# Grouped attention: f16 products of halves for q, k and v, and three-stage units of two heads

## The edit

Three things are changed together.

- Grouped attention's weights are loaded in six chunks of 128 x 2048 (v, k, four of q), and each is split in self-attention's block into an f16 high half (ScalarE) and an f16 low half (VectorE). The activations are split too. Each f32 product of the v, k and q projections becomes three f16 products. The scale of 1/1024 goes into the cos and sin tables and into the copy of v.
- Grouped attention's units get the form of self-attention's: the two heads of a unit are of two groups, their keys stand in partitions 0 to 63 and 64 to 127 of a plain array (no block-diagonal one and no memset), the probabilities are scaled by GpSimd, a third of the copies of the transposed ones is on ScalarE and the rest on VectorE, and the transposes come two units after the scores.
- Self-attention's value projection is divided into its four blocks, which stand in the first four steps of its unit loop, each behind that step's transposes.

```diff
+WCHUNKS = 2 + FH * FD // E
...
+    V_BANK = [7, 5, 7, 7]
...
+            for k in range(WCHUNKS):
+                dve.wait_ge(m.gqa_hi_done, k + 1)
+                dve.scalar_tensor_tensor(g.w_lo[k][:, :], g.w_raw[k][:, :], W_SCALE, g.w_hi[k][:, :], ALU.mult, ALU.subtract).then_inc(m.gqa_lo_done, 1)
             dve.wait_ge(loaded, 16 * m.n_self_loads)
             for o in range(EC):
                 dve.wait_ge(proj_in_psum, o + 1)
                 dve.tensor_scalar(r.qT[:, o, :], ps[:, 4 + o, :], r.bq[:, o:o + 1], AD ** -0.5, ALU.add, ALU.mult).then_inc(qv_ready, 1)
-            for o in range(EC):
-                dve.wait_ge(proj_in_psum, 2 * EC + o + 1)
-                dve.tensor_tensor(r.v[:, o, :], ps[:, 4 + o, :], r.bv[:, :], ALU.add).then_inc(qv_ready, 1)
+
+            def store_values(i):
+                dve.wait_ge(proj_in_psum, 2 * EC + i + 1)
+                dve.tensor_tensor(r.v[:, i, :], ps[:, V_BANK[i], :], r.bv[:, :], ALU.add).then_inc(qv_ready, 1)
...
+                if 0 <= n - 1 < QT:
+                    store_values(n - 1)
...
+            for k in range(WCHUNKS):
+                act.wait_ge(m.gqa_w_in[k // 2], 32)
+                if k >= 2:
+                    act.wait_ge(m.gqa_lo_done, k - 1)
+                act.activation(g.w_hi[k][:, :], g.w_raw[k][:, :], ACT.Copy, scale=W_SCALE).then_inc(m.gqa_hi_done, 1)
...
-            for i in range(QT):
-                pe.wait_ge(qv_ready, i + 1)
+            def values(i):
+                pe.wait_ge(qv_ready, EC + (i if i >= 2 else 0))
                 for c in range(EC):
-                    last = pe.matmul(ps[:, 4 + i, :], r.hT[:, c, i * P:(i + 1) * P], r.wv[:, c, :], start=c == 0, stop=c == EC - 1)
+                    last = pe.matmul(ps[:, V_BANK[i], :], r.hT[:, c, i * P:(i + 1) * P], r.wv[:, c, :], start=c == 0, stop=c == EC - 1)
                 last.then_inc(proj_in_psum, 1)
             pe.wait_ge(k_ready, EC)
-            pe.wait_ge(qv_ready, 2 * EC)
+            pe.wait_ge(qv_ready, EC)
...
+                pe.wait_ge(qv_ready, EC + QT)
...
+                if 0 <= n < QT:
+                    values(n)
...
-                if c < 0:
-
-                    dst = r.roped[:, n % 2, :].rearrange("p (g e k) -> p g e k", g=FKV, e=2)
-                    for e in range(2):
-                        last = pool.tensor_tensor(dst[:, :, e, :], a.rearrange("p (g k) -> p g k", g=FKV),
-                                                  b.rearrange("p (g k) -> p g k", g=FKV), ALU.add)
-                else:
-                    last = pool.tensor_tensor(r.roped[:, n % 2, 0:E], a, b, ALU.add)
-                last.then_inc(roped, 1)
+                pool.tensor_tensor(r.roped[:, n % 2, :], a, b, ALU.add).then_inc(roped, 1)
+            for n in range(N):
+                pool.wait_ge(recip_ready, n + 1)
+                for t, (at, w) in enumerate(((0, S), (S, P))):
+                    p = r.p[:, n % 3, :, at:at + w]
+                    last = pool.tensor_tensor(p, p, spread(r.recip[:, n % 2, 2 * t:2 * t + 2], 2, w), ALU.mult)
+                last.then_inc(probs_ready, 1)
...
+            def low_half(i):
+                dve.wait_ge(hhi_ready, i + 1)
+                at = slice(i * P, (i + 1) * P)
+                dve.tensor_tensor(r.hT_lo[:, :, at], r.hT[:, :, at], r.hT_hi[:, :, at], ALU.subtract).then_inc(hlo_ready, 1)
...
+                if i >= 1:
+                    low_half(i - 1)
+            low_half(QT - 1)
...
+                for e in range(2):
+                    dve.tensor_tensor(r.s[:, n % 2, e, :], ps[:, (2 * n + e) % 3, 0:W], r.mask[:, :], ALU.add).then_inc(masked_done, 1)
+                dve.wait_ge(masked_done, 2 * n + 2)
+                dve.tensor_reduce(r.negmax[:, n % 2, 0:2], r.s[:, n % 2, :, 0:S], AX.X, ALU.max, negate=True)
+                dve.tensor_reduce(r.negmax[:, n % 2, 2:4], r.s[:, n % 2, :, S:W], AX.X, ALU.max, negate=True).then_inc(negmax_done, 1)
+
+            def invert_sums(n):
                 dve.wait_ge(exp_done, n + 1)
-                if n >= 1:
-                    dve.wait_ge(probs_ready, n)
-                own.mark(dve.reciprocal(r.recip[:, :], r.sums[:, n % 2, :]))
-                own.wait(dve)
-                p1 = r.p[:, n % 2, 0:W1].rearrange("p (e k) -> p e k", e=2)
-                p0 = r.p[:, n % 2, W1:W1 + W0].rearrange("p (e k) -> p e k", e=2)
-                dve.tensor_tensor(p1, p1, spread(r.recip[:, 0:2], 2, S), ALU.mult)
-                dve.tensor_tensor(p0, p0, spread(r.recip[:, 2:4], 2, P), ALU.mult).then_inc(probs_ready, 1)
-
-            mask_and_max(0)
-            for n in range(len(units)):
-                if n + 1 < len(units):
-                    mask_and_max(n + 1)
-                normalise(n)
+                if n >= 2:
+                    dve.wait_ge(probs_ready, n - 1)
+                dve.reciprocal(r.recip[:, n % 2, :], r.sums[:, n % 2, :]).then_inc(recip_ready, 1)
+
+            def columns(n):
+                dve.wait_ge(pT_in_psum, n + 1)
+                if n >= 4:
+                    dve.wait_ge(av_done, n - 3)
+                bank = 3 + 2 * (n % 2)
+                dve.tensor_copy(r.pT[:, n % 4, :], ps[:, bank:bank + 2, :].rearrange("p a b -> p (a b)")[:, 0:2 * W]).then_inc(pT_ready, 1)
+
+            for n in range(N + 3):
+                if valid(n - 3) and not on_act(n - 3):
+                    columns(n - 3)
+                if valid(n):
+                    mask_and_max(n)
+                if valid(n - 1):
+                    invert_sums(n - 1)
...
+                act.wait_ge(hT_ready, i + 1)
+                at = slice(i * P, (i + 1) * P)
+                act.activation(r.hT_hi[:, :, at], r.hT[:, :, at], ACT.Copy).then_inc(hhi_ready, 1)
...
+            for n in range(N + 3):
+                if valid(n):
+                    exponent(n)
+                if valid(n - 2) and on_act(n - 2):
+                    columns(n - 2)
+                if valid(n - 3):
+                    store_heads(n - 3)
...
+            def three_products(bank, i, k):
                 for c in range(EC):
-                    last = pe.matmul(ps[:, 4 + i, :], r.hT[:, c, i * P:(i + 1) * P], r.wv[:, c, :], start=c == 0, stop=c == EC - 1)
-                last.then_inc(v_in_psum, 1)
+                    x_hi, x_lo = r.hT_hi[:, c, i * P:(i + 1) * P], r.hT_lo[:, c, i * P:(i + 1) * P]
+                    w_hi, w_lo = r.w_hi[k][:, c * E:(c + 1) * E], r.w_lo[k][:, c * E:(c + 1) * E]
+                    pe.matmul(ps[:, bank, :], x_hi, w_hi, start=c == 0, stop=False)
+                    pe.matmul(ps[:, bank, :], x_hi, w_lo, start=False, stop=False)
+                    last = pe.matmul(ps[:, bank, :], x_lo, w_hi, start=False, stop=c == EC - 1)
+                return last
+
+            for i in range(QT):
+                pe.wait_ge(hlo_ready, i + 1)
+                three_products(4 + i, i, 0).then_inc(v_in_psum, 1)
 
             def project(n):
                 i, c = ropes[n]
                 if n >= 4:
                     pe.wait_ge(rot_done, n - 3)
-                for k in range(EC):
-                    w = r.wk[:, k, :] if c < 0 else r.wq[:, k, c * E:(c + 1) * E]
-                    last = pe.matmul(ps[:, n % 4, :], r.hT[:, k, i * P:(i + 1) * P], w, start=k == 0, stop=k == EC - 1)
-                last.then_inc(proj_in_psum, 1)
+                three_products(n % 4, i, 2 + c).then_inc(proj_in_psum, 1)
...
+                for q0, k1, at in ((P, S, 0), (0, P, S)):
+                    for e in range(2):
+                        rows = slice(FD * e, FD * e + FD)
+                        last = pe.matmul(ps[:, (2 * n + e) % 3, at:at + k1], r.qT[rows, hp, b * S + q0:b * S + q0 + P],
+                                         r.kT[rows, hp // FG, b * S:b * S + k1], start=True, stop=True)
+                last.then_inc(scores_done, 1)
...
+                if n >= 1:
+                    pe.wait_ge(oT_ready, n)
+                for e in range(2):
+                    rows, g = slice(FD * e, FD * e + FD), 2 * (hp // FG) + e
+                    pe.matmul(ps[rows, 7, 0:S], r.v[:, 2 * b, g * FD:(g + 1) * FD], r.pT[:, n % 4, e * S:(e + 1) * S],
+                              start=True, stop=False, tile_position=(0, FD * e), skip_group_check=True)
+                for e in range(2):
+                    rows, g = slice(FD * e, FD * e + FD), 2 * (hp // FG) + e
+                    last = pe.matmul(ps[rows, 7, P:S], r.v[:, 2 * b + 1, g * FD:(g + 1) * FD], r.pT[:, n % 4, 2 * S + e * P:2 * S + (e + 1) * P],
+                                     start=False, stop=True, tile_position=(0, FD * e), skip_group_check=True)
+                last.then_inc(av_done, 1)
...
+            for n in range(N + 3):
+                if valid(n + 1):
+                    scores(n + 1)
+                if valid(n - 2):
+                    transposes(n - 2)
+                if valid(n - 3):
+                    weigh_values(n - 3)
...
```

(126 more changed lines are left out.)

55 lines of the change are left out of this document (18 added, 37 removed).

## The program it belongs to

```python
def _L0_attn_ref(x, Wq, bq, Wk, bk, Wv, bv, Wo, bo):        # B, S, E = 2, 256, 512; H, D = 16, 32
    ...
    scores = jnp.einsum('bhqd,bhkd->bhqk', q, k) / math.sqrt(D)
    scores = jnp.where(causal[None, None], -jnp.inf, scores) + _alibi_bias(S)[None]
    probs = jax.nn.softmax(scores, axis=-1)
    out = jnp.einsum('bhqk,bhkd->bhqd', probs, v)
    return out.transpose(0, 2, 1, 3).reshape(B, S, E) @ Wo.T + bo

def _L0_ffn_ref(x, ln_w, ff_ln_w, wq, wk, wv, wo, wg, w1, w3, w2):
    h = _rms(x, ln_w)
    q = (h @ wq).reshape(B, S, 32, 64)
    k = (h @ wk).reshape(B, S, 8, 64)
    v = (h @ wv).reshape(B, S, 8, 64)
    q, k = _rope(q, k)
    k, v = jnp.repeat(k, 4, axis=2), jnp.repeat(v, 4, axis=2)
    scores = jnp.einsum('bqhd,bkhd->bhqk', q, k) / np.float32(np.sqrt(64))
    scores = jnp.where(causal[None, None], scores, jnp.float32(-1e+30))
    attn = jax.nn.softmax(scores, -1)
    o = jnp.einsum('bhqk,bkhd->bqhd', attn, v).reshape(B, S, 2048)
    x = x + o @ wo
    ...   # router, experts

x = x + cross_attention(layernorm(x), ctx)
x = x + _L0_attn_ref(layernorm(x), ...)
x = x + _L0_ffn_ref(layernorm(x), ...)
```

## Where the time went without the edit

| | |
|---|---|
| median of 3 runs | 1627.47 us (1618.81 to 1642.88) |
| the profiled execution | 1625.22 us, span 1623.4 us, mean granted clock 0.966 |
| busy over the span | TensorE 93%, VectorE 61%, ScalarE 68%, GpSimd 38% |
| self-attention's q and k projections | from about 861 to 889 us of the span |
| self-attention's value projection (L676) | from about 889 to 903 us |
| self-attention's 16 units | from about 904 to 968 us |
| grouped v projection and 20 rope steps | from about 1001 to 1093 us |
| grouped attention's 32 units | from about 1094 to 1214 us |
| splits of the expert weights, 128 x 2048 | L1133 ScalarE 1906 ns, L1207 VectorE 2287 ns |
| VectorE in a self-attention unit, one instruction | L579 544 ns (two), L582 686, L583 409, L589 169, L596 955 (two units in three) |
| VectorE in a rope step | L821 692 ns, L822 414, L823 414; GpSimd L791 1264 |

### One profiled run, no edit

How to read it: one execution, slowest core, us unless ns; L and a number is a source line. 1 busy time by engine, 2 the same in 40 slices (tenths; PEclk the granted TensorE clock), 3 DMA queues, 4 the chain that set the end, 5 groups by cost and what they waited for, 6 DMA issues and landing times. The chain is left out here.

```text
span 1623.4 us, 36665 instructions
## 1 busy us (share of the span) xinstructions
PE 1512.0 (93%) x14882; PEld 880.5 (54%) x14882; DVE 990.2 (61%) x1792; ACT 1096.3 (68%) x1655; POOL 614.5 (38%) x282
## 2 busy tenths in 40 slices
PE   4899999999999999999978777999999699999997
PEld 2455555555555555554544443444544488888885
DVE  5655555555555555655542465338870489989885
ACT  3588888888888888888860351227880277888785
POOL 1455555555555555555520240330000201146564
PEclk9899999999999999999998788999999799999999
DMA  3111111111411111111012002000010469999996
GB/s 129 46 47 43 44 47 42 46 47 41 175 47 41 46 47 41 46 47 40 28 66 104 1 1 104 0 1 1 1 52 0 173 233 322 362 320 341 334 339 176
DMA packets 35880, 163.29 MB, mean 101 GB/s; under 512 B 4481, under 2 KB 4865, under 8 KB 26369
## 3 DMA queue, kind: packets, MB, share of 16 engines
q1 hardware_dynamic: 26928, 105.63, 18.7%
q0 software_dynamic: 8784, 55.32, 10.5%
HBM read 151.49 MB, written 9.44 MB: 99 GB/s over the span
## 5 line engine op out<-in xcount | busy, mean ns | idle before, releaser
L338 ACT ACTIVATE probs<-ps 128x1024 f32<-128x1024 f32 x512 | 495.9, 1025 | 125.6 <-PE ps L467 125.6
L359 POOL TENSOR_TENSOR krstd<-kvar,neg_half 128x16 f32<-128x16 f32 x128 | 417.9, 3265 | 397.2 <-DVE kvar L374 397.2
L482 PE MATMUL ps<-probs,v 128*17 128x256 f32 x4096 | 245.7, 380 | 0.0
L441 PE MATMUL ps<-w_hi,ctx_hi 128*128 128x512 f16 x512 | 196.6, 384 | 5.3 <-DVE ctx_lo L365 2.8
L443 PE MATMUL ps<-w_hi,ctx_lo 128*128 128x512 f16 x512 | 195.2, 381 | 0.0
L442 PE MATMUL ps<-w_lo,ctx_hi 128*128 128x512 f16 x512 | 195.2, 381 | 0.0
L1379 PE MATMUL ps<-mo_blockT,mo_w_hi 128*128 128x128 f16 x992 | 167.7, 219 | 1.1 <-ACT mo_blockT L1145 1.1
L1381 PE MATMUL ps<-mo_blockT,mo_w_lo 128*128 128x128 f16 x992 | 167.7, 219 | 0.0
L1380 PE MATMUL ps<-mo_blockT,mo_w_hi 128*128 128x128 f16 x992 | 167.7, 219 | 0.0
L482 PEld LDWEIGHTS ps<-probs,v 128*17 128x17 f32 x4096 | 107.2, 97 | 103.5 <-DVE v L385 25.1
L467 PE MATMUL ps<-q,kT 64*128 64x256 f16 x2048 | 157.3, 272 | 4.9 <-ACT probs L338 4.7
(11 more groups left out here) (246 smaller groups left out, 2717.9 us busy)
## 6 DMA issues: line engine op xcount, KB each, us to landing
ctx_raw<-in_ctx SPq DMA_DIRECT2D x128, 256.0 KB, 2.6
mo_w_raw<-in_experts SPq DMA_DIRECT2D x16, 2048.0 KB, 9.0
mo_w_raw<-in_experts SPq DMA_DIRECT2D x16, 1024.0 KB, 8.8
ga_wq<-in_ffn_wq SPq DMA_DIRECT2D x1, 4096.0 KB, 16.2
ga_wo<-in_ffn_wo SPq DMA_DIRECT2D x1, 4096.0 KB, 12.5
wkv_raw<-in_xattn_wkv SPq DMA_DIRECT2D x1, 2048.0 KB, 11.4
out<-x SPq DMA_DIRECT2D x5, 256.0 KB, 6.5
x<-in_x SPq DMA_DIRECT2D x1, 1024.0 KB, 4.9
```

Source lines behind the costliest of these rows:

```text
L338: act.activation(r.probs[:, (n % 2) * GROUPS + g, :], score_ps[g % 2].rearrange("p a b -> p (a b)"), ACT.Exp, scale=XD ** -0.5).then_inc(e ...
L359: pool.tensor_tensor(r.krstd[:, :], r.kvar[:, :], m.neg_half[:, 0:SH], ALU.pow).then_inc(krstd_done, 1)
L441: pe.matmul(kv_ps, x_hi, r.w_hi[:, at], start=c == 0, stop=False)
L482: last = pe.matmul(acc[g // 2][32 * k:32 * k + VW, (g % 2) * S:(g % 2 + 1) * S], r.v[:, n % VRING, g * GH + k, :], r.probs[:, (n % 2) * GR ...
```

## On the chip

Change in run time: -2.6%.

| | before | after |
|---|---|---|
| median of 4 runs | 1623.14 us (1618.61 to 1642.88) | 1583.54 us (1578.09 to 1593.85) |
| ratio, 95% interval | | 0.9736 (0.9700 to 0.9772) |
| span of the profiled execution | 1623.4 us | 1576.1 us |

The account below looks back on a forecast made before the run. The prediction took TensorE to bound all three places that change and summed 1627 - 20 + 1.5 - 13 - 4 = 1591 us, between 1576 and 1608; faster by over 2% 0.6, within 2% 0.37, slower 0.03.

Parts of the forecast that it names:

- Three f16 products for one f32 product, -20 us: Grouped projections: twenty rope steps and four value blocks each get 0.85 us shorter with twelve f16 products, -20 us.
- The stage as a whole, -18.5 us: Grouped v, k and q projections: -20 us from f16 products and +1.5 us from splitting activations.
- the split of the activations: Two steps making the activations' low halves ahead of the grouped projections' first product, +1.5 us.
- The splits of the weights are free: Weight splits on VectorE and ScalarE fall under 28 us of self-attention's q and k projections, at no cost.
- The value blocks fill idle time, -13 us: Self-attention's value projection, 13.8 us of TensorE, moves into its unit loop's first four steps, where TensorE starves: -13 us.
- the clock stays up: Self-attention's first unit steps: products as filling keep TensorE's clock from falling to 0.50; steps take about as long as before.
- The grouped units, -4 us: Grouped unit loop: 32 units at 3.25 us plus some 8 us filling and draining, 112 against 117 to 120: -4.
- the rival that the prediction named: Grouped unit loop loses its clock, 4.5 us a unit (+31 us), about 1627 us; a time within 2% had 0.37.
- VectorE becomes the limit: Grouped units: with TensorE's scores and values work halved and scaling on GpSimd, VectorE limits at 3.0 us a unit.

## Looking back

### Why the prediction was right

The forecast was 1591 us, and 1583.5 were measured, 2.6% faster. TensorE bounded the three places that change, and each gave time back. The largest part of the gain is the f16 products: with the v, k and q projections put back to f32, their stage took 94.3 us instead of 74.5. The grouped units gave 15 us, and the value projection inside self-attention's loop 9. That the total came within 8 us is in part luck: of the forecast terms one was 3 us too small, one 4 us too large and one 11 us too small, and the too large one hid part of the others. Point by point:

**Three f16 products for one f32 product, -20 us: right.** The step was read off two places of the profile before: four f32 products took 3.44 us and twelve f16 products of the same shape 2.61. After the change the twelve products of a rope step take 2.59 us. Undoing this part alone cost 19.8 us in the stage. The Trainium skill, in FP8 and Floating Point Precision, section TensorE Precision Notes, gives true FP32 as four passes through the array; the traces agree, with 0.86 us for an f32 product of 512 columns and 0.216 for an f16 one.

**The stage as a whole, -18.5 us, measured -21.4: too little by 3.** The forecast held 1.5 us for the split of the activations ahead of the first product. It cost nothing there: from the first transpose to the first v product are 3.5 us with the split, and 3.5 without it when the projections are put back to f32 (3.1 in the kernel before). And the forecast had left out that the k step now has four transposes instead of eight: 95.9 us against 94.3 with f32 projections in both.

**The splits of the weights are free: right.** VectorE's six ran from 859.5 to 872.8 us, while TensorE did self-attention's q and k projections. With the value blocks in the loop, that stretch is 30.2 to 30.6 us in the kernels with the splits and 30.7 in the one without.

**The value blocks fill idle time, -13 us: right in kind, too large.** It was worth 9 us. The stretch ahead of the loop lost its 14.1 us, but the loop grew by 4.8 us, where the forecast had under 1. The growth stands in the first five units, into which the blocks went: from the first unit's maxima to the sixth's are 20.7 us with the blocks and 15.7 before. The forecast had taken those units to last about 20 us before, read off windows of 10 us in which the loop seemed to begin at 904; it began at 907.6. And "the clock stays up" holds only while the blocks last: at the loop's start it was 1.00 instead of 0.67, but from 920 to 950 us it went to 0.59, 0.75 and 0.50, where the kernel with the values ahead of the loop had 0.50, 0.70 and 0.83. Over the whole loop 34 us had been at the low clock before, and 27 were after: most of it was moved, not removed.

**The grouped units, -4 us: the step that failed; they gave 15.2.** The direction and the cause, TensorE, were right: it needed 3.53 us a unit and was never idle, and with the two heads on two halves of the array it needs 0.85 for scores, 0.80 for transposes and 0.81 for values, 2.46 us. When TensorE had to wait for the first head's products before it issued the second's, a unit took 4.35 us and the stretch 156.9 us instead of 106.3. The Trainium skill, in TensorEngine Tiling (Array Packing), section Key Properties, says that tiles work independently, and that "Different tiles can execute LdWeights and Matmul in parallel"; the traces agree, with the scores of two heads in 0.92 us side by side and 1.89 us with the wait. What failed was the pace. The forecast took 3.25 us a unit from self-attention's loop of the same form, whose windows of 10 us mix both clock levels (0.83 and less). Cut at three units each, that loop of the kernel before shows two paces (timeline of VectorE's maxima, then windows):

```profile
936.72 0.69 DVE L582 TENSOR_REDUCE sa_negmax<-sa_s 128x2 f32<-128x512 f32 x1
...
945.63 0.69 DVE L582 TENSOR_REDUCE sa_negmax<-sa_s 128x2 f32<-128x512 f32 x1
...
918.33:932.09 13.76, 10.74 (x60) 7.57 (x60) 8.08 (x18) 6.55 (x26) 4.83 (x6) 0.50 0.01 2
936.72:945.63 8.91, 6.09 (x62) 4.46 (x60) 7.96 (x17) 6.44 (x26) 4.84 (x6) 1.00 0.00 0
```

At 0.50 three units take 13.76 us, 4.59 each, and at 1.00 they take 8.91, 2.97 each. The grouped units have the full clock from 1080 us on and take 2.98 us each. So the form was the right one to compare with, and its pace at the full clock was in the profile before. Only the first 17 us of the grouped units are at 0.63 and 0.58; the rival that the prediction named, a loop that stays at the low clock at 4.5 us a unit, came true for two units (4.64 us each) and no longer. The stage before was 121.5 us and not 117 to 120. And 112 us against 117 to 120 would have been -5 to -8; the sum took -4, which does not follow from its own figures.

**"VectorE becomes the limit": not alone.** The forecast added up 3.0 us a unit from VectorE's durations, and a unit takes 2.98, but VectorE is 89% busy in it (44.57 of 50 us): part of the time it waits for TensorE's transposes, and TensorE for its mask. Of the 1.07 us that TensorE saved in a unit (3.53 to 2.46), 0.55 came through. With the scaling given back to VectorE and all copies to ScalarE, VectorE's durations add up to 3.47 us, and VectorE did set the pace: 98% busy, 3.12 us a unit. The start-to-start times of VectorE's instructions are shorter than their durations, by up to 0.1 us each, so even this is below the 3.53 before. The stretch stayed at 106.4 us, because its start and end were 3 us shorter in that trace. So GpSimd's share and the divided copies brought 0.14 us a unit, and nothing that the stretch shows.

**What stays open.** Why the granted clock holds at 1.00 in the grouped units and changes between its two levels in self-attention's, which have the same form, wasn't tested. The rows show TensorE 84% busy in the first (41.86 of 50 us) and 68% in the second at the full clock (6.09 of 8.91 us). The same code of self-attention's stage took 137.7, 138.0 and 143.0 us in three traces with that clock, which is as large as half the gain from the value blocks. The last stage, whose code is the same in all, took 405.1 to 411.8 us, so 2 us of difference there say nothing about the change. No run halved TensorE's products without the three stages, or brought the three stages with the old products; that TensorE had no idle time before speaks against the stages as the cause of the gain, and whether they are needed to reach it isn't shown.

### What to carry to other kernels

Price a change of TensorE's form by start-to-start times of the same shape elsewhere in the profile: the f16 term came out to a tenth of a microsecond a step. Don't carry over the pace of a similar loop without looking at its granted clock, and cut stages at the first and last instruction of a line, not at round windows: these two cost the prediction most of the 11 us in one term and of the 4 in another. Before work is moved off an engine, sum its start-to-start times, not its durations: VectorE, which by its durations would have needed 3.47 us a unit with all of the old work, took 3.12.

### What the hardware showed beside that

- Two products on different halves of the array ran side by side in whatever order they were issued: with both products of one head ahead of both of the other, scores still took 0.93 us and values 0.66 and 0.40 us, and the stage 106.6 us. Only a wait undid it.
- A wait of TensorE for its own products is dear: two a unit, together with the lost overlap, made a unit of 2.98 us one of 4.35 us and undid the whole change (1.0024). From the starts of the records, a wait costs about 0.3 us: 0.22 us of idle array, and a first record that takes 0.32 us to the next start instead of 0.22. The rest is the lost overlap.
- Filling TensorE's idle time at the start of a loop kept the clock at 1.00 for 21 us, and the loop then fell to 0.50 later on.
- The same loop form took 2.97 us a unit at a granted clock of 1.00 and 4.59 at 0.50.
